# Reordering ScalarE and VectorE in the first feed-forward rounds of a fused transformer block

**Trace summary.** How to read it: one execution, slowest core, us unless ns; L and a number is a source line. 1 busy time by engine, 2 the same in 40 slices (tenths; PEclk the granted TensorE clock), 3 DMA queues, 4 the chain that set the end, 5 groups by cost and what they waited for, 6 DMA issues and landing times.

```text
span 215.7 us, 3882 instructions; the slowest of 8 cores (213.6 to 215.7 us)
## 1 busy us (share of the span) xinstructions
PE 205.2 (95%) x1359; PEld 183.2 (85%) x1359; DVE 153.5 (71%) x405; ACT 134.4 (62%) x304; POOL 129.5 (60%) x85
## 2 busy tenths in 40 slices
PE   7799578999999899999999999999999999999995
PEld 2597467999998798899899899899889989989784
DVE  3844457777666789599789669939949957985642
ACT  2547926877879757766666647738456655754620
POOL 2403200000019976999799798798888979859610
PEclk9999889999999999999999999999999999999999
DMA  6899998698664597074047028007305500000002
GB/s 132 239 320 319 338 316 286 251 272 225 226 226 150 189 301 272 0 267 173 3 150 284 6 99 305 38 8 292 141 0 194 199 2 2 3 0 0 0 3 97
DMA packets 6790, 34.12 MB, mean 158 GB/s; under 512 B 880, under 2 KB 1392, under 8 KB 3824
## 3 DMA queue, kind: packets, MB, share of 16 engines
q1 hardware_dynamic: 6768, 33.83, 46.9%
HBM read 33.31 MB, written 0.52 MB: 157 GB/s over the span
## 4 chain that ended last, share of the span: by engine, by line
PE 85%; DMA 5%; ACT 3%; DVE 2%; issue 2%; SPq 1%; DVEq 0%; ACTq 0%
PE bank L501 23%; PE bank L597 19%; PE bank L375 11%; PE bank L409 11%; PE bank L438 5%; DMA raw<-wv 5%; PE bank L545 3%; PE bank L567 3%; PE bank L553 3%; PE bank L569 2%; PE bank L575 2%; SPq L349 1%; ACT wo_hi L700 1%; ACT qk_hi L700 1%; PE bank L577 1%
## 5 line engine op out<-in xcount | busy, mean ns | idle before, releaser
L1088 POOL TENSOR_TENSOR qk_lo<-raw,qk_hi 128x1024 fp32r<-128x1024 f32 (+1 forms) x23 | 47.5, 2082 | 39.9 <-ACT qk_hi L700 39.9
L409 PE MATMUL bank<-xt_hi,gu_hi 128*128 128x256 f32 x112 | 29.2, 297 | 3.9 <-issue 2.5
L409 PEld LDWEIGHTS bank<-xt_hi,gu_hi 128*128 128x128 f32 x112 | 22.1, 197 | 4.9 <-issue 2.9
L501 PE MATMUL bank<-xt_hi,qk_hi 128*128 128x256 f32 x160 | 25.9, 284 | 0.0
L501 PE MATMUL bank<-xt_lo,qk_hi 128*128 128x256 f32 x160 | 25.2, 280 | 0.1
L501 PE MATMUL bank<-xt_hi,qk_lo 128*128 128x256 f32 x160 | 25.2, 279 | 0.0
L409 PE MATMUL bank<-xt_lo,gu_hi 128*128 128x256 f32 x98 | 24.7, 288 | 0.0
L958 DVE TENSOR_TENSOR at_lo<-bank,at_hi 128x512 fp32r<-128x512 f32 x16 | 11.0, 689 | 15.7 <-ACT at_hi L745 15.7
L501 PEld LDWEIGHTS bank<-xt_hi,qk_hi 128*128 128x128 f32 x160 | 21.6, 188 | 0.6 <-ACT xt_hi L752 0.3
L501 PEld LDWEIGHTS bank<-xt_lo,qk_hi 128*128 128x128 f32 x160 | 21.5, 188 | 0.3 <-issue 0.3
L501 PEld LDWEIGHTS bank<-xt_hi,qk_lo 128*128 128x128 f32 x160 | 21.5, 188 | 0.0
(11 more groups left out here) (164 smaller groups left out, 542.8 us busy)
## 6 DMA issues: line engine op xcount, KB each, us to landing
raw<-qk SPq DMA_DIRECT2D x7, 1280.0 KB, 6.7
raw<-wo SPq DMA_DIRECT2D x8, 1024.0 KB, 6.3
raw<-gate_up SPq DMA_DIRECT2D x7, 1024.0 KB, 13.7
raw<-down SPq DMA_DIRECT2D x7, 512.0 KB, 13.8
raw<-qk SPq DMA_DIRECT2D x5, 256.0 KB, 6.7
raw<-wv SPq DMA_DIRECT2D x2, 512.0 KB, 10.6
raw<-wv SPq DMA_DIRECT2D x1, 1024.0 KB, 7.0
acc<-x SPq DMA_DIRECT2D x2, 256.0 KB, 3.1
```

The lines of the kernel that those rows point to most:

```text
L409: nc.tensor.matmul(ff_bank(r, which)[:, f * SEQ:(f + 1) * SEQ], gu_hi[:, r % 2, 2 * which + f, kb * P:(kb + 1) * P], x_part[:, kb, :], sta ...
L501: mm = nc.tensor.matmul(unit_bank(u)[:, h, :], w[:, tile, kb * P:(kb + 1) * P], x_part[:, kb, :], start=(n, kb) == (0, 0), stop=(n, kb) == ...
L1088: nc.gpsimd.tensor_tensor(lo[:, tiles, :], raw[:, slot_of((kind, n)), tiles, :], f32(hi[:, tiles, :]), ALU.subtract).then_inc(w_lo_done[ki ...
```

**Old kernel.**

| what | number |
|---|---|
| measured, median of 3 (lowest to highest) | 216.8 us (216.12 to 217.01) |
| profiled execution: its time, span of its slowest core | 217.61 us, 215.7 us |
| busy in the span: TensorE, VectorE, ScalarE, GpSimd | 95%, 71%, 62%, 60% |
| chain that ended last: TensorE's share | 85% |
| 22.5 to 35 us: TensorE busy, granted clock, DMA busy | 8.70 of 12.50 us, 0.86, 1.01 |
| 35 to 70 us: TensorE busy, granted clock, DMA busy | 34.36 of 35.00 us, 1.00, 0.70 |
| 70 to 214 us: TensorE busy, granted clock, DMA busy | 142.45 of 144.00 us, 1.00, 0.32 |
| starts of consecutive L409 matmuls | 0.21 us apart from 25.5 to 28.0, 0.12 us apart from 28.8 |
| comparisons of rounds 0, 1, 2, 3, 4, 5 (L832) start at | 28.27, 35.90, 41.47, 47.30, 53.12, 59.03 us |
| last hidden product (L858), last sum of squares (L452), last comparison (L832) start at | 68.30, 68.92, 71.12 us |

**Task.**

```
x: [8, 256, 512] f32                       # one [256, 512] sequence per core
xn  = layernorm(x)
q, k = rope(xn @ wq), rope(xn @ wk)        # 32 query heads, 8 key/value heads, 128 wide
v   = xn @ wv
att = softmax(mask(q k^T / sqrt(128))) v   # causal, sliding window of 128
ffn = (silu(xn @ gate_w.T) * (xn @ up_w.T)) @ down_w.T   # 1792 wide; int32 weights in {-1, 0, 1} times scales
out = x + att @ wo + ffn
```

**Modification.** ScalarE does all three swaps before the first squares, and the high part of the value difference comes before the squares of round 1's gates instead of after them. VectorE computes the low values and the value difference ahead of the first comparison, not behind it. The last comparison, which follows the last round, is moved ahead of the hidden product and low part of that round. No operation is added or removed, and TensorE, GpSimd and the loads are as before.

```diff
@@ ScalarE
-            swap_halves(KEYS)
-            swap_halves(QUERIES_A)
+            for u in range(UNITS):
+                swap_halves(u)
             find_peak(0, 0)
-            swap_halves(QUERIES_B)
             for t in range(TILES):
                 values_high(0, t)
             for r in range(PAIRS):
                 find_peak(r, 1)
+                if r == 0:
+                    value_difference_high(0)
                 if r + 1 < PAIRS:
                     find_peak(r + 1, 0)
-                if r == 0:
-                    value_difference_high(0)
                 silu(r)
@@ VectorE
             dve.wait_ge(small_loaded, 16)
+            for t in range(TILES):
+                values_low(0, t)
+            value_difference(0)
             for r in range(PAIRS):
                 compare(r)
                 low_if_large(r)
-                if r == 0:
-                    for t in range(TILES):
-                        values_low(0, t)
-                    value_difference(0)
                 if r + 1 < PAIRS:
                     cast_gate_or_up(r + 1, 0)
                     cast_gate_or_up(r + 1, 1)
@@
                 if 1 <= r < 1 + UNITS:
                     add_sin(r - 1)
+                if r == PAIRS - 1:
+
+                    compare(PAIRS)
                 hidden(r)
                 h_low(r)
                 if 1 <= r < 1 + UNITS:
                     rotated_low(0, r - 1)
-            compare(PAIRS)
             low_if_large(PAIRS)
```

**Effect.** The kernel now needs 0.55% less time.

The changed kernel took 216.01 us (median of 22 runs, 214.62 lowest) against 216.82 us (22 runs). The ratio is 0.9945 with a 95% interval of 0.9919 to 0.9972: faster, by 1.2 us of the forecast 5.6.

A forecast was written before the change was run, and what follows sets the result against it. TensorE, held up by its neighbours, was taken to bound the first feed-forward rounds. Waits of 2.47 and 1.42 us plus 1.4 us of clock gave 5.3 us, the last comparison 0.3 us: 5.6 us in total, 211.2 us, range 209.8 to 213.4.

The forecast's parts named there:

- The step that failed: Last comparison: TensorE's 0.58 us wait at 71.31 goes, the last hidden product starts some 0.8 us later; 0.3 us net gain.
- First wait: TensorE's 2.47 us wait for the first cast of gates; moving the swap ahead of ScalarE's squares removes 2.47 us.
- Second wait: TensorE's 1.42 us wait for round 1's cast, behind the low values and their difference; the new order removes 1.42 us.
- The sum of the early part: First feed-forward rounds: both waits removed and the granted clock staying full, together 5.3 us.
- The term that was sized too high: With no first pause the granted clock stays full: some 15 matmuls at 0.09 us saved each give 1.4 us.
- Kept: TensorE is 98 to 99% busy after the first rounds, so time won there should stay won.
- The way I had given to the other side: Early squares and values collide, comparison limits rounds, loads come no earlier, hidden product costs 0.8 us: 217.6 us; slower 0.01.

**Why the prediction was wrong: a subtraction moved from the end of one GpSimd instruction into the start of the next.**

The forecast was 211.2 us in a range of 209.8 to 213.4; the kernel took 216.01 us, a ratio of 0.9945 to the kernel before. The comparisons below use 215.6 us for it, the median of the 14 runs that the ratio counts.

- **Main cause.** The last comparison was put ahead of the last round's hidden product on VectorE. That made the low part of this product (a subtraction) begin 0.20 us after the start of a subtraction on GpSimd, where it had begun 0.19 us before it, in the last 0.24 us of GpSimd's earlier one. It then stood still until GpSimd's instruction ended and took 2.70 us instead of 0.79. TensorE waited 2.0 us for it in all eight cores, and in five of them the granted clock fell afterwards (0.68 over the 4 us from 68 us in the slowest core). That the overlap is the cause, and not the order on VectorE, is shown by a kernel with the whole change in which GpSimd waits for this low part before it starts: 211.65 us, with the low part at 0.69 us.
- **The step that failed.** I had put the last comparison down as a gain of 0.3 us net: 0.58 us of TensorE's wait gone, less a hidden product some 0.8 us later. Moved by itself it costs 3.1 us (220.01 against 216.87 us), and the change without it takes 212.63 us, 3.0 us less than the 215.6 us of the change with it. Of these 3.0 us, 1.9 us are in the mean of all cores: the new wait of 2.0 us in place of the old one of 0.58, and the clock where it fell. The rest comes of the slowest core setting the time, as the clock fell only in some cores. I followed the product's later start only on its own engine and never asked what GpSimd does at 70.6 us, though GpSimd was in the same trace. That trace also held the warning, a cast of the last round of 2.50 us where the casts of the other rounds took 0.69 us. The product itself started 0.92 us later within the round, but its low part only 0.38 us, since before the change ScalarE came to the high part 0.6 us late from casts of its own. A delay of 0.38 us was enough to pass from the end of one GpSimd instruction into the next.
- **Where there was no overlap, the move was worth more than I had said.** With GpSimd held back, the whole change is 0.98 us faster at the median than the change with the last comparison in its old place (211.65 against 212.63 us). Up to 0.1 us of it is the low part itself, 0.69 instead of 0.79 us.
- **First wait: right.** The third swap behind the squares held back the product, the cast and TensorE. With it moved, TensorE went from the values to the gates without a pause. The swap moved by itself gave 213.87 and 214.55 us, against 216.87 us.
- **Second wait: right.** With the low values ahead of the first comparison the 1.42 us of the slowest core are gone, and one other core keeps 0.34 us. With the swap moved and the low values in their old place, 1.70 us of it stood.
- **The sum of the early part: 5.3 us forecast, 4.2 us measured** (216.87 to 212.63 us), 3.8 us in the mean of all cores and runs, and 4.79 us by the mean start of round 1's comparison in the two profiled runs. The two waits alone were put at 3.9 us. The term that was sized too high is therefore the clock: 1.4 us. In the profiled run of the kernel before only the four cores of one die had a low clock behind the first wait (0.79 between 24 and 32 us); the other four had waits of 1.9 to 2.9 us at full clock. I read one core, the slowest. No run takes the clock away by itself, so this part is worked out from the cores and not shown.
- **Kept: right.** 4.79 us at round 1 were still 4.79 us at round 5, and with the last comparison in its old place 3.8 us of the mean core span were won at the end. The loads were busy from 22.5 to 35 us before and after, and no engine of the slowest core waited for one between 20 and 60 us after the change. The way I had given to the other side, that early squares and loads take it all back, did not come about; what came was a loss at the other end of the feed-forward rounds.

**What to carry to other kernels.**

When a move shifts a VectorE instruction on the path of the end, look at what GpSimd does in that moment. Here a subtraction with both inputs in SBUF, and a cast as well, stood still until the GpSimd instruction that they had run into was over. Where in it they began decided whether the subtraction took 0.8 or 2.7 us, and 0.2 us on the safe side is no margin. The price is not seen as a wait of VectorE but as a long instruction, so compare the longest of a group with its median. Where GpSimd has slack, one wait that lets the short instruction on the path go first can cost nothing: here it turned 215.6 us into 211.65.

**What the runs showed of the hardware that I had not expected.**

- The length of the collision is what GpSimd's instruction has left to run, plus some 0.55 us. With 2.16 us left the subtraction took 2.70 us (2.69 to 2.71 us over the eight cores of the kernel with the whole change and the eight of that with the last comparison moved alone), with 0.50 us left 1.05 us (one core with the last comparison put back), with 0.24 us left 0.79 us, and 0.69 us with GpSimd idle. A cast that met 1.95 us took 2.50 us instead of 0.69. GpSimd pays too: its subtraction of 128x1024 took 2.83 us when VectorE got in ahead of it, and 2.40 us when it ran by itself.
- The same wait of 2.0 us did not cost the same on every core: in the changed kernel the granted clock fell behind it in five cores of eight, with the last comparison moved alone in three of eight. The two levels are seen in the starts of the matmuls of 512 columns, 0.43 us apart at the low one (1.2 GHz) and 0.23 us at the full one (2.4 GHz). The slowest core sets the time, so it pays the wait and the clock together.
